# A grouped convolution on TensorE with the roles of its operands exchanged: the input windows as the weights, the band matrices moving in products of 128 columns

## The edit

In every product of the convolution, the window of one sequence becomes the weights (128 x 128) and the band matrix moves (128 columns). The sums then come out with positions on the partitions, as the FFN wants its weights, and each bank holds one sequence. VectorE's transposes and their buffer are gone, and the bias is added from PSUM. The order of the FFN kernel's rows changes, and its load becomes one transfer. Each convolution has 48 products of 128 columns in place of 24 of 256.

```diff
@@ buffers and semaphores
-    conv_sum = sb("conv_sum", [P, 2, GROUPS, P])
-    win_high, win_low, conv_acc, conv_turned = sem("win_high"), sem("win_low"), sem("conv_acc"), sem("conv_turned")
+    win_high, win_low, conv_acc = sem("win_high"), sem("win_low"), sem("conv_acc")
@@ SyncE
             def load_kernel():
                 sp.wait_ge(qkv_acc, 6 * QUADS)
-                for i in range(4):
-                    sp.dma_start(kernel_u8[TURN * i:TURN * (i + 1), :, :].rearrange("j (n q) f -> j n q f", q=2),
-                                 ffn_k.rearrange("(n j i q) f -> i j n q f", n=4, j=TURN, i=4)[i]).then_inc(kernel_in, 16)
+                sp.dma_start(kernel_u8[:, :, :], ffn_k.rearrange("(j q) f -> j q f", q=PH)).then_inc(kernel_in, 16)
@@ GpSimd
-                pool.wait_ge(kernel_in, 64)
+                pool.wait_ge(kernel_in, 16)
@@ VectorE
-            def turn_conv(t, r, c):
-                if live(t - 1):
-                    dve.wait_ge(conv_added, 2 * t)
-                for half in range(2):
-                    dve.wait_ge(conv_acc, 2 * t + half + 1)
-                    sums = conv_ps[half][:, :].rearrange("p (g b j) -> p b g j", g=2, b=2)
-                    nc.vector.transpose(conv_sum[:, :, 2 * half:2 * half + 2, :], sums).then_inc(conv_turned, 1)
-
             def add_conv_bias(t, r, c):
                 dve.wait_ge(convb_in[c], 16 * (r + 1))
-                dve.wait_ge(conv_turned, 2 * (t + 1))
...
                 for b in range(2):
                     part = slice(4 * b, 4 * b + 4)
+                    dve.wait_ge(conv_acc, 2 * t + b + 1)
                     if live(t - 1):
                         dve.wait_ge(conv_low, 2 * t + b - 1)
                     nc.vector.tensor_tensor(conv[:, :, part].rearrange("p q g o -> p g q o"),
-                                            conv_sum[:, b, :, :].rearrange("p g (q o) -> p g q o", q=PH),
+                                            conv_ps[b][:, :].rearrange("p (g q o) -> p g q o", g=GROUPS, q=PH),
                                             convb_sb[:, c, part, :].unsqueeze(2).to_broadcast([P, 4, PH, GC]),
                                             ALU.add).then_inc(conv_added, 1)
...
-                turn_conv(...)          (ahead of each add_conv_bias, in five places)
@@ TensorE
                 pe.wait_ge(win_low, t + 1)
-                for g in range(GROUPS):
-                    if g % 2 == 0 and live(t - 1):
-                        pe.wait_ge(conv_turned, 2 * t + g // 2 - 1)
-                    n = 0
-                    for d in range(2):
-                        for band, w in ((bands_hi, win_hi), (bands_hi, win_lo), (bands_lo, win_hi)):
-                            last = pe.matmul(conv_ps[g // 2][:, (g % 2) * 2 * NJ:(g % 2 + 1) * 2 * NJ], band[:, d, g, :],
-                                             w[:, c, :, g, d:d + NJ], start=(n == 0), stop=(n == 5))
-                            n += 1
-                    if g % 2 == 1:
-                        last.then_inc(conv_acc, 1)
+                for b in range(2):
+                    if live(t - 1):
+                        pe.wait_ge(conv_added, 2 * t + b - 1)
+                    for g in range(GROUPS):
+                        n = 0
+                        for d in range(2):
+                            for w, band in ((win_hi, bands_hi), (win_lo, bands_hi), (win_hi, bands_lo)):
+                                last = pe.matmul(conv_ps[b][:, g * P:(g + 1) * P], w[:, c, b, g, d:d + NJ], band[:, d, g, :],
+                                                 start=(n == 0), stop=(n == 5))
+                                n += 1
+                    last.then_inc(conv_acc, 1)
```

More of the change, by code:

```diff
@@ L1134, in quad @@
                     add_x(q + 2, 0, 1, 2, 3)
-                turn_conv(*at(q, 0, 1))
                 add_conv_bias(*at(q, 0, 1))
@@ L1146, in quad @@
                 if live(q + 1, QUADS):
-                    turn_conv(*at(q, 0, 2))
                     add_conv_bias(*at(q, 0, 2))
@@ L1177, in _ @@
             add_x(2, 0, 1, 2, 3)
-            turn_conv(*pair(0, 0))
             add_conv_bias(*pair(0, 0))
-            turn_conv(*at(0, 0, 1))
             add_conv_bias(*at(0, 0, 1))
@@ L1186, in _ @@
             vals_low_part(3, 2, 3)
-            turn_conv(*at(0, 0, 2))
             add_conv_bias(*at(0, 0, 2))
```

## The program it belongs to

```python
def _L0_cond2_ref(x, c, weight, c_weight, bias):
    # x (128, 64, 1024); weight (64, 16, 9)
    out = lax.conv_general_dilated(x, weight, window_strides=(1,), padding=[(4, 4)],
                                   dimension_numbers=('NCH', 'OIH', 'NCH'), feature_group_count=4)
    ctx = jnp.einsum('nd,od->no', c, c_weight)
    return out + ctx[:, :, None] + bias[None, :, None]

def _L0_ffn_ref(x, kernel, scale):
    w = kernel.astype(x.dtype) * 2.0 - 1.0
    return scale * jnp.einsum('bsi,if->bsf', x, w)

x = x + attn(cond(x, cond_128, ...), ...)          # first block
x = x + _L0_ffn_ref(_L0_cond2_ref(x, cond_128, ...), kernel, scale)
```

## Where the time went without the edit

| | before |
|---|---|
| median of 3 runs | 2323.69 us (2323.08 to 2324.36) |
| profiled execution, its own time | 2321.84 us |
| its span in the trace | 2320.0 us, granted TensorE clock 0.991 |
| PE (matmuls) busy | 2255.0 us, 97% |
| PEld (weight loads) busy | 2009.1 us, 87% |
| DVE (VectorE) busy | 1251.4 us, 54% |
| ACT (ScalarE) busy | 403.5 us, 17% |
| POOL (GpSimd) busy | 958.0 us, 41% |
| chain that ended last | PE 90%, DVE 3%, DMA 2%, POOL 2% |

### Profiler output for the unedited kernel

The page is one execution under the profiler, slowest core; times in us unless marked ns, Lnnn a source line. Parts: engine busy times, 40 slices in busy tenths (PEclk is TensorE's granted clock), DMA queues, the critical chain, the costliest instruction groups (busy, mean ns, idle before and its releaser), DMA issues.

```text
span 2320.0 us, 53623 instructions
## 1 busy us (share of the span) xinstructions
PE 2255.0 (97%) x20966; PEld 2009.1 (87%) x20966; DVE 1251.4 (54%) x2070; ACT 403.5 (17%) x699; POOL 958.0 (41%) x608
## 2 busy tenths in 40 slices
PE   6989999999999999999999979999999999999999
PEld 5888999898999999998989858888888888888887
DVE  4244555555554546454645666555555555555554
ACT  3111111111010101111111212222222222222221
POOL 1344333334343343434343555444444444444442
PEclk9999999999999999999999989999999999999999
DMA  6312222221212121212122167777777777777773
GB/s 205 114 52 80 70 80 70 71 78 63 87 63 87 58 92 57 93 57 90 59 75 68 61 185 195 201 192 195 194 199 198 199 194 193 197 198 203 203 195 121
DMA packets 183769, 295.37 MB, mean 127 GB/s; under 512 B 30692, under 2 KB 113636, under 8 KB 183524
## 3 DMA queue, kind: packets, MB, share of 16 engines
q1 hardware_dynamic: 183596, 292.62, 42.9%
HBM read 172.74 MB, written 119.80 MB: 126 GB/s over the span
## 4 chain that ended last, share of the span: by engine, by line
PE 90%; DVE 3%; DMA 2%; POOL 2%; issue 1%; SPq 1%; ACT 0%; DVEq 0%; POOLq 0%; ACTq 0%
PE qkv_ps L1277 29%; PE qkv_ps L1287 14%; PE qkv_ps L1459 10%; PE vo_ps L1459 10%; PE y_ps L1326 9%; PE score_ps L1442 8%; PE qkv_ps L1326 4%; PE y_ps L1256 3%; PE vo_ps L1317 2%; PE score_ps L1304 1%; POOL xb L610 1%; DVE probs_t L1016 1%; POOL y_lo L601 0%; DMA x<-xb_d 0%; POOL scores L593 0%
## 5 line engine op out<-in xcount | busy, mean ns | idle before, releaser
L1277 PE MATMUL qkv_ps<-y_hi,wqk_hi 128*128 128x256 f32 x2048 | 585.2, 286 | 20.1 <-DVE v_sb L973 9.7
L1277 PE MATMUL qkv_ps<-y_lo,wqk_hi 128*128 128x256 f32 x2048 | 577.0, 282 | 0.0
L1277 PE MATMUL qkv_ps<-y_hi,wqk_lo 128*128 128x256 f32 x2048 | 576.4, 281 | 0.0
L601 POOL TENSOR_TENSOR y_lo<-y_sum,y_hi 128x512 fp32r<-128x512 f32 x128 | 162.1, 1288 | 636.0 <-ACT y_hi L763 636.0
L1277 PEld LDWEIGHTS qkv_ps<-y_hi,wqk_hi 128*128 128x128 f32 x2048 | 387.1, 189 | 31.0 <-DVE v_sb L973 13.5
L1277 PEld LDWEIGHTS qkv_ps<-y_lo,wqk_hi 128*128 128x128 f32 x2048 | 387.3, 189 | 0.8
L1277 PEld LDWEIGHTS qkv_ps<-y_hi,wqk_lo 128*128 128x128 f32 x2048 | 387.5, 189 | 0.0
L678 POOL TENSOR_TENSOR conv_lo<-conv,conv_hi 128x512 fp32r<-128x512 f32 x128 | 176.2, 1398 | 395.7 <-ACT conv_hi L834 395.7
L610 POOL TENSOR_TENSOR xb<-x_sb,bo_sb 128x1024 f32<-128x1024 f32 x64 | 248.4, 3881 | 102.3 <-DMA xb_d<-xb 102.3
L1016 DVE STREAM_TRANSPOSE probs_t<-scores 32x256 f32<-32x256 f32 x512 | 223.0, 436 | 8.4
L670 POOL TENSOR_TENSOR win_lo<-win,win_hi 128x1032 fp32r<-128x1032 f32 x64 | 160.8, 2513 | 118.6 <-ACT win_hi L825 118.6
(11 more groups left out here) (156 smaller groups left out, 4002.8 us busy)
## 6 DMA issues: line engine op xcount, KB each, us to landing
x_sb<-in_x_dram SPq DMA_DIRECT2D x64, 512.0 KB, 4.8
xb_d<-xb SPq DMA_DIRECT2D x64, 512.0 KB, 2.9
x<-xb_d SPq DMA_DIRECT2D x64, 512.0 KB, 4.4
x_d<-x SPq DMA_DIRECT2D x64, 512.0 KB, 3.7
win<-x_d SPq DMA_DIRECT2D x512, 64.0 KB, 3.9
x_res<-x_d SPq DMA_DIRECT2D x64, 512.0 KB, 4.3
out_dram<-result SPq DMA_DIRECT2D x64, 512.0 KB, 3.0
vals_d<-vals SPq DMA_DIRECT2D x64, 256.0 KB, 2.4
```

Of the source, the lines that this page charges most:

```text
L601: nc.gpsimd.tensor_tensor(y_lo[:, slot, :, cols], y_sum[:, :, rows_of(b)], y_hi[:, slot, :, cols].bitcast(F32), ALU.subtract).then_inc(y_l ...
L1277: last = pe.matmul(qkv_ps[i % 2][:, half * 2 * P:(half + 1) * 2 * P], w[:, h, cols], y[:, slot, h, :], start=(n == 0), stop=(n == 3 * HC - 1))
```

## Timing with the edit

New time over old: 1.0661, so slower.

| | before | after |
|---|---|---|
| median | 2324.03 us (4 runs, 2323.08 to 2327.56) | 2478.32 us (4 runs, 2474.92 to 2481.74) |
| ratio to before | | 1.0661 (95% interval 1.0642 to 1.0680) |
| profiled execution, its span | 2320.0 us | 2479.9 us |
| PE busy | 2255.0 us, 97% | 2413.9 us, 97% |
| DVE busy | 1251.4 us, 54% | 1167.8 us, 47% |

A forecast was written before the change was run, and what follows sets the result against it. TensorE's own stream was taken to set the time: 48 products of 0.116 to 0.121 us make 2.7 to 2.9 us more a pair, 175 to 186 us over 64 pairs; likeliest 2505 us, range 2400 to 2800 us.

The forecast's parts named there:

- TensorE's stream sets the time: Convolution and FFN chain: each TensorE block starts as the last ends; 24 products take 2.90 us, an FFN bank's 16 3.65 us.
- VectorE's relief buys next to nothing: VectorE's transposes of the sums, 90.8 us, go, but TensorE waited for the work behind them once, for 0.5 us.
- a load of 128 columns holds its path for an estimated 102 ns: Convolution's weight loads: 64 columns more cost 51 ns; about 102 ns a load hides behind 256 moving columns, not 128.
- 13 ns are paid by every product: Convolution's products: some 13 ns each besides 0.42 ns a column; with the load, about 0.116 to 0.121 us a product.
- the upper bound, 0.121 us: Upper end for a 128-column convolution product: 48 make 5.8 us, 2.9 us more a pair, 186 us in all.
- short fp32r products may fall to the pace of plain fp32: Rival: convolution's 128-column products start every 0.211 us, a convolution takes 10.1 us, the kernel 2786 us; three chances in ten.
- this lower rival: Hidden load in the convolution: 0.067 us a product, 20 us more in all, 2343 us; about one and a half in ten.
- the way to no loss: Convolution: loads cost nothing, 13 ns not paid per product, TensorE stays at 2.9 us, freed VectorE saves a few: 2320 us.
- The misread rows: Rows from 34.13 to 35.82 us, taken as plain fp32 products of 128 columns starting every 0.211 us.

## Afterwards

### Why the prediction was right in its direction and main mechanism, and too high by 27 us

The prediction said 2505 us (2400 to 2800), 181 us more than before; measured were 2478.32 us, 154.3 us more. **The main cause is the load of the weights: every product of the convolution has to load 128 columns of fp32r weights, which lets a product start only every 0.111 us, and a product that moves 128 columns is too short to hide it.** 48 products at 0.111 us take 5.31 us a pair, where 24 of 256 columns took 2.90 us at 0.121 us; 64 pairs make 154 us. The proof is in what each operand's size does to the distance between starts, at the full granted clock. Every row but the marked one is the changed kernel with only the products of its convolution made narrower or wider, so that its sums are not the convolution's:

| columns of weights | columns moving | start to start | kernel |
|---|---|---|---|
| 64 | 128 | 0.060 us | 2322.86 us |
| 128 | 64 | 0.112 us | clock fell, 2659.77 us |
| 128 | 96 | 0.110 us | clock fell, 2550.12 us |
| 128 | 128 (the changed kernel) | 0.111 us | 2478.32 us |
| 128 | 192 | 0.111 us | 2478.78 us |
| 128 | 256 | 0.1185 us | 2496.17 us |

Point by point:

- That TensorE's stream sets the time, and that VectorE's relief buys next to nothing: right. The transposes' 90.8 us went, VectorE's busy time fell by 83.6 us, and VectorE only waited longer for TensorE (175.3 us ahead of the bias addition). The kernel before with nothing but its products cut in two, transposes and roles kept, took 2477.39 us, as long as the changed kernel within the intervals (ratios 1.0682, 1.0652 to 1.0712, and 1.0661, 1.0642 to 1.0680). So neither the exchange of roles nor the missing transposes can be seen in the time; the doubled number of loads is all of it.
- That a load of 128 columns holds its path for an estimated 102 ns, which hides behind 256 moving columns and not behind 128: right in the mechanism. The estimate doubled the difference between the lengths of two loads, 138 ns for 64 columns and 189 ns for 128. The length as shown isn't the pace: in the changed kernel a load is shown for 192 ns, and the next one starts 0.11 us after it. Taking away 64 columns of weights in the changed kernel took 0.051 us off each product (0.111 to 0.060 us) and all of the 154 us off the kernel.
- That 13 ns are paid by every product, on top of whichever is the longer, load or columns, so that a product takes 0.116 to 0.121 us: this is the step that was mis-sized. It measured 0.111 us. The 13 ns came from products of 256 and 512 columns. With 64 columns of weights, 128 columns moved in 0.060 us, which leaves 6 ns beyond 128 x 0.42 = 54 ns. How the 0.111 us divide into a load and an addition, no run shows. The 2505 us stand for 181 / 64 = 2.83 us more a pair, (2.90 + 2.83) / 48 = 0.1194 us a product; measured were 5.31 / 48 = 0.1106 us, and 48 x 64 x (0.1194 - 0.1106) = 27 us, all that the forecast had too much. Half of that came from leaning towards the upper bound, 0.121 us, the pace of 256-column products, for which no reason was given: its own terms, 102 + 13 = 115 ns, give 48 x 0.115 = 5.52 us a convolution and 2323.7 + 64 x 2.62 = 2491 us, 13 us above the measured time. (At that lower bound it had 175 us more in all, where its terms give 168 to 171 us.)
- That short fp32r products may fall to the pace of plain fp32, 0.211 us, for a kernel of 2786 us, given three chances in ten: it didn't happen; 128 fp32r columns moved in 0.060 us when the load was halved. The same run sinks the notion that short products move at half rate. Its price came from a misreading, told below.
- That the loads stay hidden and the columns alone count, 2343 us: this lower rival fell with the changed kernel's 0.111 us. Its price was too high as well. With half the weights the kernel took 2322.86 us and not 2343, as a product of 128 columns took 0.060 us and not 0.067.
- That the weight loads cost nothing and 48 products take no more than the 24 did, 2320 us, as the way to no loss: the first half is false for 128 columns of weights. With 64 columns of them, 48 products did take the 2.90 us of the 24.

The misread rows are those at 34 us of the trace before. They are not products of the kind that the convolution has but TensorE's transposes of weights against an identity matrix, and their 0.211 us match the pace of these transposes at the lower clock. The same operation later in the trace before, in PE's timeline and in two windows (PEclk is the third number from the end):

```profile
50.08 1.97 PE L1240 MATMUL score_ps<-ident,rows_z 128*128 128x128 f32 x8
51.84 1.86 PE L1240 MATMUL vo_ps<-ident,qk_t 128*128 128x128 f32 x8
...
88.34 1.09 PE L1379 MATMUL score_ps<-ident,wo_rows 128*128 128x128 f32 x8
89.19 0.49 PE L1287 MATMUL qkv_ps<-wv_hi,y_hi 128*128 128x512 f32 x1
```

```profile
50.10:51.80 1.70, 1.70 (x11) 1.70 (x9) 1.29 (x2) 0.88 (x2) 0.17 (x1) 0.50 0.59 176
88.30:89.30 1.00, 1.00 (x17) 0.97 (x10) 0.84 (x2) 0.12 (x1) 0.00 (x0) 1.00 0.00 0
```

At a granted clock of 0.50 the transposes start every (51.84 - 50.08) / 8 = 0.220 us, at 1.00 every (89.19 - 88.34) / 8 = 0.106 us. At 34 us the clock is not on record: the trace's clock entries begin at 36.45 us, and a window before that shows 1.00 only for want of one. Right at 36.45 us the starts of the transposes go from 0.213 to 0.109 us. So these rows give no ground for 2786 us, nor for the upper end of the range, 2800 us: at the clock of the convolution they start as close together as the changed kernel's products.

The Trainium skill, "TensorE: Matmul & The Clock Gate", section "LDWEIGHTS (loading the stationary operand)", has the load time grow with the columns of the weights at P / 1.2 ns. An estimate from it is 107 ns for 128 columns and 53 ns for 64. The trace of the changed kernel agrees within some 4 ns, with 0.111 us from start to start. With 64 columns of weights the distance was 0.060 us, a bound from above only, since 128 moving columns need 54 ns of it by themselves. The same page's section "Back-to-back issue gap" has the distance between products set by load and product together, with about 81 ns for a stream of 128-column products; for fp32r weights the measurement here is 0.111 us, and the measurement decides.

### What to carry to other kernels

The pace of a stream of fp32r products, each with new weights, was here the longer of two things: 0.111 us for 128 columns of weights, and 0.42 ns for each column that moves with some 6 to 14 ns more (0.060 us at 128 columns, 0.1185 to 0.121 at 256, 0.227 at 512, all at the upper clock). Before exchanging operands to save another engine a transpose, count the weight loads: here the other orientation needed twice as many for the same sums, because the band's 128 columns were all there was to move, and that costs TensorE 2.4 us a pair to save VectorE 1.4 us that nobody waited for. When load time paces the products, more columns per load are free (up to 192 here) and fewer columns save nothing. And before a rate is taken from a few rows early in a trace, look whether the granted clock is on record there: half the clock looks like half the rate.

### What the runs showed of the hardware that was not expected

With fewer columns of the bands moving in each product (64 or 96 in place of 128) and the same loads, the granted clock fell though PE had no idle time. Over 1900 to 2300 us the mean granted clock was 1.00 in the changed kernel; with 64 columns it was 0.85 there, and the span's mean was 0.918, with 96 columns 0.960. After 48 products of 64 columns the FFN's first bank took 6.09 us and not 3.71. So cutting the moving columns in half, with the rest of the kernel alike, made it 181 us slower (2659.77 against 2478.32 us), since the clock fell: within a convolution the starts went from 0.112 us at the upper level to 0.213 us at the lower. Over the whole stage the convolution's products took 66 us more (405.5 against 339.8 us, from start to start), and the output projection and the FFN, whose code is the same, 115 us more (850.4 against 735.0 us). At 128 columns the clock held in all the runs here. Why it falls while PE is busy, no run here shows.
